# A token tower's first step in another order, its position rows added one batch a step, its layers written out

## What was changed

The position rows of batches 3 to 7 are added one batch a step, ahead of the step's first MLP add, where all five were added in one block after step 0. The layer loop is written out on TensorE, VectorE and ScalarE, and so are the middle steps of layer 0. Layer 0's w2 is rounded ahead of step 0 and its low part is taken behind step 0's scan; w1's low part is taken ahead of the first scan. The first small activation is a Gelu. The first scan reads its input from a bank of psum_h, and two of its four direct products are issued ahead of the wait for it. GpSimd takes the first norm's root of batch 2 ahead of the gathers of batch 7.

```diff
--- before.py
+++ after.py
@@ -270,6 +270,10 @@
         b2_added = sem("b2_added")
         block = ctx.enter_context(nc.Block())
 
+        def u_bank(j):
+
+            return psum_y[0:NP, 0, :] if later(j) else psum_h[0:NP, 0, :]
+
         def loads(l):
 
 
@@ -296,24 +300,24 @@
                 (b2_added, NB * l, b2_loaded, [(b2[:, :], A["L0_tok_b2"][ds(l, 1), :].to_broadcast([P, D]))]),
             ]
 
-        def layers(eng, step, after_first=None):
+        def layers(eng, step):
 
 
             def layer(l, last):
                 step(l * NB, 0, True, True, w2_of=l)
-                if after_first and not later(l):
-                    after_first()
                 step(l * NB + 1, 1, True, True)
-                with eng.Fori(1, NB // 2 - 1) as pair:
-                    for parity in range(2):
-                        step(l * NB + pair * 2 + parity, parity, True, True)
+                if l == 0:
+                    for j in range(2, NB - 2):
+                        step(j, j % 2, True, True)
+                else:
+                    with eng.Fori(1, NB // 2 - 1) as pair:
+                        for parity in range(2):
+                            step(l * NB + pair * 2 + parity, parity, True, True)
                 step(l * NB + NB - 2, 0, True, not last)
                 step(l * NB + NB - 1, 1, not last, not last, next_of=None if last else l + 1)
 
-            layer(0, False)
-            with eng.Fori(1, L - 1) as l:
-                layer(l, False)
-            layer(L - 1, True)
+            for l in range(L):
+                layer(l, l == L - 1)
 
         LOADED = 32
 
@@ -355,8 +359,11 @@
                 pool.tensor_tensor(xr, xr, b2[:, :].unsqueeze(1).to_broadcast([P, TT, D]), ALU.add).then_inc(b2_added, 1)
 
             def step(j, more, more2):
+                if not later(j):
+                    n1.pool_rstd(pool, S.minus_half, 2)
+                    embedding.pool_gather(pool, NB - 1)
                 add_b2(j)
-                if more2:
+                if later(j) and more2:
                     n1.pool_rstd(pool, S.minus_half, j + 2)
                 if more:
                     n2.pool_rstd(pool, S.minus_half, j + 1)
@@ -370,9 +377,10 @@
                 embedding.pool_gather(pool, b)
             n2.pool_rstd(pool, S.minus_half, 0)
             n1.pool_rstd(pool, S.minus_half, 1)
-            for b in range(5, NB):
+            for b in range(5, NB - 1):
                 embedding.pool_gather(pool, b)
-            with pool.Fori(0, STEPS - 2) as j:
+            step(0, True, True)
+            with pool.Fori(1, STEPS - 2) as j:
                 step(j, True, True)
             step(STEPS - 2, True, False)
             step(STEPS - 1, False, False)
@@ -382,7 +390,7 @@
             act.wait_ge(decay_loaded, 32)
             act.activation(decay_all[:, :], decay_in[:, :], ACT.Sigmoid).then_inc(decay_ready, 1)
 
-            act.activation(hid[0:NP, 0, 0:1], decay_in[:, 0:1], ACT.Identity).then_inc(hid_ready, 2)
+            act.activation(hid[0:NP, 0, 0:1], decay_in[:, 0:1], ACT.Gelu).then_inc(hid_ready, 2)
 
             def turn(j, parity):
 
@@ -424,7 +432,7 @@
                 act.activation(w2_s[:, 0, :, :], w2[:, :, :], ACT.Identity).then_inc(w2_hi, 1)
 
             def step(j, parity, more, more2, w2_of=None, next_of=None):
-                if w2_of is not None:
+                if w2_of is not None and later(w2_of):
                     high_w2(w2_of)
                 if next_of is not None:
                     high_ssm(next_of)
@@ -445,6 +453,7 @@
             high_ssm(0)
             turn(0, 0)
             high_w1(0)
+            high_w2(0)
             turn2(0)
             turn(1, 1)
             layers(act, step)
@@ -461,7 +470,7 @@
             def scan(j):
                 dve.wait_ge(u_done, j + 1)
                 dve.wait_ge(step_loaded, 16 * ((j >> 3) + 1))
-                dve.tensor_tensor_scan(state[:, :], decay[:, 0:1].to_broadcast([NP, T]), psum_y[0:NP, 0, :],
+                dve.tensor_tensor_scan(state[:, :], decay[:, 0:1].to_broadcast([NP, T]), u_bank(j),
                                        0.0, ALU.mult, ALU.add).then_inc(state_ready, 1)
                 dve.wait_ge(state_ready, j + 1)
                 dve.tensor_copy(state_s[:, :], state[:, :]).then_inc(state_hi, 1)
@@ -530,6 +539,8 @@
                 low_hid(j, 0)
                 if more:
                     scan(j + 1)
+                if w2_of is not None and not later(w2_of):
+                    low_w2(w2_of)
                 low_hid(j, 2)
                 low_hid(j, 4)
                 if more:
@@ -542,6 +553,8 @@
                     low_xn1T(j + 2, parity)
                 if next_of is not None:
                     low_w1(next_of)
+                if isinstance(j, int) and j + 3 < NB:
+                    embedding.vector_embed(dve, j + 3)
                 add_o(j, 0)
                 if more:
                     low_xn2T(j + 1)
@@ -555,22 +568,18 @@
             norm1(0)
             low_ssm(0)
             low_xn1T(0, 0)
+            low_w1(0)
             scan(0)
             embedding.vector_embed(dve, 1)
             add_y(0)
             norm2_stats(0)
             norm2_apply(0)
-            low_w1(0)
             norm1(1)
             low_xn2T(0)
             low_xn1T(1, 1)
             embedding.vector_embed(dve, 2)
 
-            def embed_others():
-                for b in range(3, NB):
-                    embedding.vector_embed(dve, b)
-
-            layers(dve, step, embed_others)
+            layers(dve, step)
 
         @block.tensor
         def _(pe):
@@ -589,19 +598,28 @@
                 pe.wait_ge(ssm_split, (j >> 3) + 1)
                 for n, (x_part, w_part) in enumerate(TERMS):
                     for k in range(DK):
-                        mm = pe.matmul(psum_y[0:NP, 0, :], ssm_s[:, w_part, SSM_B + k * NP:SSM_B + (k + 1) * NP], xn1T_s[:, parity, x_part, k, :],
+                        mm = pe.matmul(u_bank(j), ssm_s[:, w_part, SSM_B + k * NP:SSM_B + (k + 1) * NP], xn1T_s[:, parity, x_part, k, :],
                                        start=(n == 0 and k == 0), stop=(n == 2 and k == DK - 1))
                 mm.then_inc(u_done, 1)
 
             def ssm_out(j, parity):
-                pe.wait_ge(state_ready, j + 1)
-                for t in range(TT):
+                def direct(t):
                     tok = slice(t * P, (t + 1) * P)
                     out = psum_y[:, t // 2, (t % 2) * D:(t % 2 + 1) * D]
                     for n, (x_part, w_part) in enumerate(TERMS):
                         for k in range(DK):
                             pe.matmul(out, xn1T_s[:, parity, x_part, k, tok], ssm_s[:, w_part, SSM_D + k * D:SSM_D + (k + 1) * D],
                                       start=(n == 0 and k == 0), stop=False)
+
+                ahead = () if later(j) else (0, 2)
+                for t in ahead:
+                    direct(t)
+                pe.wait_ge(state_ready, j + 1)
+                for t in range(TT):
+                    tok = slice(t * P, (t + 1) * P)
+                    out = psum_y[:, t // 2, (t % 2) * D:(t % 2 + 1) * D]
+                    if t not in ahead:
+                        direct(t)
                     if t == 0:
                         pe.wait_ge(state_split, j + 1)
                     pe.matmul(out, state_s[:, tok], ssm_s[:, 0, SSM_C:SSM_D], start=False, stop=False)
```

## The program it belongs to

```python
# tokens (8, 512), emb (8000, 256), L = 4 layers, S = 64 states, F = 1024
x = emb[tokens] + pos_emb[:T][None]
for l in range(L):
    z = layernorm(x, ln1_s[l], ln1_b[l])
    u = einsum('btd,ds->bts', z, B[l])
    H = scan over t of  h = sigmoid(A_diag[l]) * h + u_t
    x = x + einsum('bts,sd->btd', H, C[l]) + einsum('btd,de->bte', z, D[l])
    h = layernorm(x, ln2_s[l], ln2_b[l])
    h = gelu(einsum('btd,df->btf', h, w1[l]) + b1[l], approximate=False)
    x = x + einsum('btf,fd->btd', h, w2[l]) + b2[l]
x = layernorm(x, lnf_s, lnf_b)
...
```

## Baseline

| what | us |
|---|---|
| median of three runs (2412.2 to 2420.29) | 2418.24 |
| the profiled execution's own time | 2413.54 |
| its span in the trace | 2411.8 |
| PE busy (share of the span) | 2070.9 (86%) |
| DVE busy | 1609.7 (67%) |
| ACT busy | 1338.1 (55%) |
| POOL busy | 727.1 (30%) |
| first L619 matmul of step 0, step 1, step 2 (start in the span) | 51.16, 94.75, 130.55 |
| start of the second half of the output products (L637) in two steps in a row later in layer 0 | 214.80, 244.79 |
| the five position adds after step 0 (L200, start and length) | 95.91, 6.26 |
| the tower's share of the span | about the first 1010 |

### Its profile

The page is one execution under the profiler, slowest core; times in us unless marked ns, Lnnn a source line. Parts: engine busy times, 40 slices in busy tenths (PEclk is TensorE's granted clock), DMA queues, the critical chain, the costliest instruction groups (busy, mean ns, idle before and its releaser), DMA issues. The chain is left out here.

```text
span 2411.8 us, 41556 instructions
## 1 busy us (share of the span) xinstructions
PE 2070.9 (86%) x13087; PEld 1640.6 (68%) x13087; DVE 1609.7 (67%) x4682; ACT 1338.1 (55%) x2662; POOL 727.1 (30%) x837
## 2 busy tenths in 40 slices
PE   3899999999999999958885395599999999888992
PEld 2799989998999899836564274355666656555782
DVE  4666666666666666446775596788888888676335
ACT  3455555555555555525554685487888888721330
POOL 5211111111111111132354676022222222257452
PEclk8899999999999999979997698599999999989996
DMA  5640010001000000023233343422222222153556
GB/s 114 187 36 0 11 37 1 0 10 39 1 0 10 3 1 0 1 84 54 37 63 59 99 138 132 163 82 81 82 82 68 62 81 83 26 157 129 157 163 248
DMA packets 212273, 167.69 MB, mean 70 GB/s; under 512 B 109184, under 2 KB 170160, under 8 KB 212080
## 3 DMA queue, kind: packets, MB, share of 16 engines
q1 hardware_dynamic: 192608, 121.80, 19.3%
q0 software_dynamic: 14240, 38.35, 4.9%
q10 hardware_dynamic: 5232, 5.14, 0.6%
HBM read 91.07 MB, written 74.14 MB: 68 GB/s over the span
## 5 line engine op out<-in xcount | busy, mean ns | idle before, releaser
L619 PE MATMUL psum_h<-xn2T_s,w_s 128*128 128x512 f32 x1536 | 386.5, 402 | 8.0 <-ACT hid L437 3.9
L637 PE MATMUL psum_o<-w_s,hid_s 128*128 128x256 f32 x3072 | 387.0, 284 | 1.0 <-DVE hid_s L520 1.0
L637 PEld LDWEIGHTS psum_o<-w_s,hid_s 128*128 128x128 f32 x3072 | 373.9, 188 | 3.1 <-DVE hid_s L520 1.5
L436 ACT ACTIVATE hid_s<-psum_h,b 128x512 fp32r<-128x512 f32 x256 | 176.5, 690 | 340.3 <-PE psum_h L619 325.0
L619 PEld LDWEIGHTS psum_h<-xn2T_s,w_s 128*128 128x128 f32 x1536 | 283.6, 191 | 85.4 <-ACT hid L437 22.2
L2147 DVE CUSTOM_DVE_ANT_0 ra_z<-ra_psum_s,rhat 128x128 f32<-128x128 f32 (+3 forms) x512 | 227.7, 481 | 77.4 <-PE ra_psum_s L2288 76.8
L2097 ACT ACTIVATE ra_z<-ra_z,ra_nm 128x128 f32<-128x128 f32 (+3 forms) x512 | 244.8, 557 | 0.0
L2025 POOL TENSOR_SCALAR_AFFINE_SELECT ra_z<-ra_z 128x512 f32<-128x512 f32 x128 | 81.9, 640 | 417.6 <-DVE ra_z L2183 417.6
L520 DVE TENSOR_TENSOR hid_s<-hid,hid_s 128x1024 fp32r<-128x1024 f32 x128 | 156.0, 1223 | 35.4 <-ACT hid L437 34.4
L437 ACT ACTIVATE hid<-psum_h,b 128x512 f32<-128x512 f32 x256 | 174.5, 682 | 0.0
L2300 PE MATMUL ra_psum_p<-ident,ra_z 128*128 128x128 f32 x1280 | 173.1, 284 | 1.0 <-ACT turned L2089 1.0
(11 more groups left out here) (398 smaller groups left out, 4183.9 us busy)
## 6 DMA issues: line engine op xcount, KB each, us to landing
ex_slots<-blank SPq DMA_DIRECT2D x1, 10296.0 KB, 33.7
ex_zT<-ex_slots SPq DMA_DIRECT2D x78, 132.0 KB, 2.4
ex_rows<-ex_slots SPq DMA_DIRECT2D x8, 1056.0 KB, 9.7
w<-in_L_tok_w SPq DMA_DIRECT2D x8, 1024.0 KB, 6.4
ra_scratch<-ra_hi SPq DMA_DIRECT2D x32, 256.0 KB
ra_scratch<-ra_lo SPq DMA_DIRECT2D x32, 256.0 KB
ra_q_st<-ra_scratch SPq DMA_DIRECT2D x128, 64.0 KB, 1.9
ra_k_st<-ra_scratch SPq DMA_DIRECT2D x128, 64.0 KB, 1.9
```

Source lines behind the costliest of these rows:

```text
L436: act.activation(hid_s[:, 0, m, :], psum_h[:, m % 2, :], ACT.Gelu, bias=b1[:, m:m + 1])
L619: mm = pe.matmul(psum_h[:, m % 2, :], w1_s[:, w_part, k, m * P:(m + 1) * P], xn2T_s[:, x_part, k, :], start=(n == 0 and k == 0), stop=(n = ...
L637: mm = pe.matmul(psum_o[:, t // 2, (t % 2) * D:(t % 2 + 1) * D], hid_s[:, h_part, m, t * P:(t + 1) * P], w2_s[:, w_part, m, :], start=(at ...
```

## On the chip

The edit saved 0.63% of the run time.

The changed kernel takes 2401.22 us (median of six runs, 2398.39 to 2408.93) against 2418.86 us before (six runs, 2412.2 to 2420.29; the first three of them gave the 2418.24). The ratio is 0.9937, 95% interval 0.992 to 0.9955: 17.6 us less. The profiled execution took 2398.58 us, with a span of 2395.9.

The account below looks back on a forecast made before the run. No engine is full at the tower's start; from step 2 TensorE bounds it at 30.0 us a step. Terms 11.4 + 5.8 + 3.8 = 21.0 us, 20.5 kept: 2418.2 - 20.5 = 2397.7 us, range 2388 to 2408.

Parts of the forecast that it names:

- Step 0 starts at about 48.5 us instead of 51.2: Ahead of step 0: its first matmul at about 48.5 us instead of 51.2, first Gelu at 51.3 instead of 57.5.
- The root near 58 us, the scan done near 62: Step 0: GpSimd's batch 2 root, behind eight gathers, done near 58 us; scan near 62, just as TensorE gets there.
- The third tile at 52.7 us, the output products of step 0 at 71, then the usual time to the next step, 11.4 us in all: Step 0: TensorE's third tile at 52.7 us, not 58.8; output products near 71, not 82.3; 11.4 us, earlier start included.
- Step 1 becomes a 30.0 us step, 5.8 us less: Step 1: with one position add a step, not five in one block delaying the scan, 30.0 us, saving 5.8.
- the half microsecond kept back for the adds in the later steps: Later steps: gain kept at 20.5 us instead of the summed 21.0, since these steps now carry an add.
- The loop's return, 3.8 us: Layer loop: writing out the layers takes away the loop's return, one wait of 3.80 us.
- The straight code brings instruction waits: Six newly written stretches: a 3.80 us wait each, 22.8 us, time about 2420; chances 0.06 within 0.3%, 0.02 slower.

## Looking back

### Why the prediction came out near, and the step that missed

The main cause of the gain is that VectorE's two late scans now come when TensorE gets to them. Before, TensorE waited 3.49 us for the scan in step 0 and 4.15 us in step 1 and ran at a lower clock after each (granted 0.50 from 72 to 76 us and 0.59 from 109 to 113); now it waits 1.22 us and not at all. Steps 0 and 1 together went from 79.51 to 67.70 us, 11.8 of the 16.7 us that the tower lost. Undoing single parts shows where this comes from: with GpSimd's root back behind its gathers the output products of step 0 began 8.5 us later in the step, and step 0 rose by 4.2 us, as a clash told below did not come then; with the five position adds back in one block step 1 rose by 6.3 us.

The forecast was 2397.7 us, range 2388 to 2408; measured were 2401.2. The forecast's terms add up to 21.0 us, those of the profiled execution to 16.7. Point by point:

- *Step 0 starts at about 48.5 us instead of 51.2*, by moving w1's split to the first scan, two products ahead of the wait for that scan, and an earlier second norm: it started at 48.76. Right. In the trace the split runs ahead of the scan, beside the products that the scan waits for (28.39 to 30.68 us, the scan from 30.83); batch 0's second norm comes 0.24 us earlier, and batch 1's first norm, which had stood behind the split, 2.46. No run undid these moves one by one.
- *The root near 58 us, the scan done near 62*: the root was done at 57.67 and the scan ran from 60.37 to 61.58. Right, but TensorE was there sooner than forecast and waited 1.22 us for it.
- *The third tile at 52.7 us, the output products of step 0 at 71, then the usual time to the next step, 11.4 us in all*: this is the step that failed, at its end. The tile came at 53.15 and the products began at 69.62, 1.4 us sooner than forecast. Then TensorE waited 2.60 us among them and ran the next 32 in 5.58 us instead of 4.10. Step 1 started at 86.42 us instead of the 83.5 that the forecast implied, so the term was 8.4 us and not 11.4. The forecast gave no price to w2's split in its new place behind the scan. It put 2.3 us more on VectorE's queue just where the hidden tiles' low parts stand, and GpSimd's b2 add beside it made that 4.65 us. With the split moved into a gap ahead of step 0, the wait fell to 0.39 us and step 0 to 33.9 us; with the add moved away instead, to 0.25 and 34.4 us. With the split in the gap the term is 12.2 us. The kernel before had this price on show, in the first step of layer 1, where w1's split falls beside a b2 add:

```profile
302.83 2.38 POOL L355 TENSOR_TENSOR x<-x,b 128x1024 f32 x1 [3.41 <-DMA b<-in_L_tok_b]
...
303.35 4.01 DVE L498 TENSOR_TENSOR w_s<-w,w_s 128x2048 fp32r<-128x2048 f32 x1 [0.57 <-ACT w_s L418]
```

- *Step 1 becomes a 30.0 us step, 5.8 us less*: it took 30.04, 5.77 less. Right, and the half microsecond kept back for the adds in the later steps was not needed: steps 2 to 7 take 30.03 to 30.05 us with them and 30.03 to 30.05 with the adds back in one block, though from step 1 on each took 3.4 us beside the b2 add instead of 1.2. The idle time of VectorE there was large enough.
- *The loop's return, 3.8 us*: steps 2 to 30 fell by 2.52 us. The wait did go, and a kernel with the loop put back showed it again, 3.54 us, with these steps 2.48 us longer. But it had covered part of a layer boundary: TensorE now waits 0.43, 0.82 and 0.21 us in the first step of layer 2, none of which it did before. The two steps around the return fell from 65.36 to 62.04 us (3.32), and another 0.80 was given back in small pieces over the rest. The largest, 0.35 us, is step 22 (30.34 us): there ScalarE's first Gelu starts 1.96 us after the step's first matmul, against 1.59 in the step before, and TensorE waits 0.33 us for it. With the loop back the step takes 29.97 us, so this piece belongs to the written-out layers; why ScalarE starts later there stays open.
- *The straight code brings instruction waits*, the way to the other side: it did not come; no wait of TensorE in the tower of the changed kernel is without a releasing engine, as that of 3.80 us was.

One part of the change gave nothing by itself. With w2's rounding and the table load put back ahead of the first Gelu, the output products started 3.5 us later in the span, but step 0 took 37.16 us against 37.66, as the b2 add then no longer met the split. What the earlier Gelus won, that meeting took back.

On the loop, the Trainium skill, "Runtime: NRT & Kernel Launch", section "Instruction fetch mechanics", says that a taken branch whose target is out of the fetched window forces a fetch before execution goes on. The trace agrees: the wait of 3.8 us names no engine, stands where the layer loop returns, goes when the layers are written out and comes back with the loop, and each time a packet of the instruction queue begins inside it (at 553.8 us in the kernel before, at 538.0 with the loop put back, none around the same place in the changed kernel).

### What to carry to other kernels

Work that is moved off the critical path lands somewhere else in a queue: price it there, by what stands behind it, and by what the engine beside it does at that moment. Where VectorE and GpSimd both read large SBUF tiles, count their overlapping instructions one after the other, and look for a gap on VectorE before giving it a place. A wait that stands at a boundary may hide a shorter one; take the difference of whole steps, and not the wait, as the gain.

### What the runs showed of the hardware

A VectorE instruction that met a GpSimd add over SBUF grew, in the cases below, by 1.3 to 2.4 us, never by more than the add's length. Split of w2: 2.29 us alone, 4.65 us beside a b2 add of 2.40 us (2.29 + 2.36). Two low parts: 2.35 and 4.70. Position add: 1.22 and 3.41. Cast of the state: 0.43 and 1.73. Second norm: 1.38 and 3.38. It goes the other way as well: in the changed kernel the second b2 add, at 77.15 us, takes 4.09 us beside two VectorE instructions that keep their 1.22 us each, a subtract from 76.64 and a position add from 77.78.

The Trainium skill, "SBUF — State Buffer", section "Who interferes with whom", says that the pair of ports which the two engines share is an exclusive lock, and that the order of issue decides who blocks. The trace agrees in the sums, and on the order in two places: in the kernel before, a b2 add from 302.83 us keeps its 2.38 us and w1's split from 303.35 takes 4.01; in the changed kernel a subtract from 107.30 us keeps its 1.23 us and the b2 add from 107.53 takes 3.24 instead of 2.40. The starts of the rows do not always tell who was first: where w2's split grew, its row begins at 62.79 us and the add's at 62.88, and the add from 77.15 us waited for a position add whose row begins at 77.78.

After the same wait of 2.60 us in step 0 TensorE's granted clock was 0.59 over 4 us (74.4 to 78.4) in the changed kernel and 0.60 with the position adds back in one block, but 1.00 with layers 1 and 2 back in a loop. What decides it no run here shows.
